# A transformer block on one core: steady projections, values and outputs on two 64-row halves of the array that change places, the context's last 64 channels doubled, the ends reordered

## The chip, the cores and the metric

One Trainium2 chip, one of its cores. The metric is the device time of one execution in microseconds (us), the median of several runs. All times below are us unless marked ns. TensorE multiplies, VectorE, ScalarE and GpSimdE work on elements, SyncE issues DMAs; each has a queue of its own and works through it in order.

## What is computed

For 4 samples of 512 tokens with 256 channels: self-attention over an adaptively normalised x (16 heads of 64, rotary positions on queries and keys), cross-attention to a context of 512 tokens with 192 channels, and a GELU MLP of width 1024. Cut to what matters:

```
def _attn(xq, ctx, wq, wkv, wo, bo):
    q = _heads(xq @ wq)
    k, v = jnp.split(ctx @ wkv, 2, axis=-1)
    k = _heads(k); v = _heads(v)
    q = _rope(q, sq, cq); k = _rope(k, sk, ck)
    a = jax.nn.softmax(jnp.einsum('bhnd,bhmd->bhnm', q, k) * DH ** (-0.5), axis=-1)
    o = jnp.einsum('bhnm,bhmd->bhnd', a, v)
    o = o.transpose(0, 2, 1, 3).reshape(xq.shape[0], xq.shape[1], MID)
    return o @ wo + bo

x = _attn(_adaln(x, cond, ...1), the same, sa_...) + x
x = _attn(_adaln(x, cond, ...1), _ln(context, ...), ca_...) + x      # context: 192 channels
x = gelu(_adaln(x, cond, ...2) @ ff_w1 + ff_b1) @ ff_w2 + ff_b2 + x
```

## The kernel before, in words

Every product is taken as three products of fp32r parts (high x high, high x low, low x high), so each operand exists as `_hi` and `_lo`. The attention is cut into 64 pairs of heads (`PAIRS`: 2 sublayers x 8 x 4 samples; a pair is one unit with two heads), two pairs make a quad (32 `QUADS`), and a quad has two jobs, its K and its Q projection (64 `JOBS`; job j belongs to quad j // 2, and even j is K). Quads 0 to 15 are self-attention (phase 0), 16 to 31 cross-attention (phase 1), whose K and V come from the context.

The loop on every engine runs over periods p = 0 to 63, with a hand-written order. On TensorE a period (L859 and on) holds: for i = 0 to 3 the scores of pair p (`score`, L777; lines L800 to L806, products on two 64-row halves of the array, one head each) and the raw scores whose maximum pair p+1 needs (`peak`, L810, products in L833, also two halves); the sums of pair p-1 (`total`, L843); the averages of pair p (`average`, L855); transposes for a norm in eleven of the periods (L717); the projection of job p+4 (`project`, L721, products in L701 to L703); V of a quad in odd periods (`project_v`, L743) or the output projection of a quad in even ones (`project_out`, L758). Here "period" numbers count from 0; the first scores stand at 46.7, and period 38 begins at 628.97.

A job has two results e = 0 and 1 (even and odd channels of the rotation), of 128 output rows x 512 tokens, in PSUM banks 3 and 4. Each is six products of 512 columns with all 128 rows of the array: two channel groups kt by three parts. With a context of 192 channels, kt holds 96 of them, so 96 rows are used. V and outputs are 24 products of 256 columns each, in banks 5 and 6 (r = 0 and 1). Averages and totals use all 128 rows and 64 columns of the array.

On VectorE a period holds: the four maxima of pair p+1 (L1037), `normalise` of pair p-1 (L1042 to L1047), layer norm statistics in some periods, `low_o` (L1051), the low part of q and k (L1055), the rope products of job p+4 (`rotate`, L1064, e = 0 and 1, which read the job's banks), and in even periods the addition of the outputs to x (`add_out`, L1080, r = 0 and 1). GpSimdE adds up probabilities (L409, L414) and finishes the rotation (L419, L420); SyncE then moves the rotated rows to the halves that q and k need (`land`) and moves the maxima (`land_max`). ScalarE takes the exponentials (L539), the inverse sums, context or x rows for a norm (`norm_rows`, L496), the high part of q and k (L553), weights (L532), `high_o` (L565), and copies V (L571).

Three waits of TensorE matter here (`side_free` waits for `o_added` of the outputs or `v_kept` of the values). `peak(g, 0)` writes banks 4 and 5, so it waits for the rope products of both e of the job that was projected one period ago, for `add_out(r=0)` or the copy of V, and for the high q and k. The output projection waits for `o_low` of the pair before, that is for `low_o`. The scores wait for maxima, low q and k, and `o_low` of two pairs before.

```
def peak(g, i):
    p = g - 1
    if i == 0:
        pe.wait_ge(qk_high, g + 1)
        if p >= 0 and is_job(p + 3):
            pe.wait_ge(roped, 2 * (p + 3) + 2)
...
    if i < 2:
        side_free(p - 1, i)
```

After the last period comes the MLP (`mlp`, L920 and on; `down` in L946), whose hidden blocks and down projections alternate, with one addition to x (L1156) and one store of 512 KB per sample.

## Time and profile before

| | |
|---|---|
| Median of 3 runs | 1118.23 (1118.04 to 1118.33) |
| Profiled execution, its own time | 1118.14 |
| Its span, first to last instruction | 1116.3 |
| Granted clock of TensorE, mean | 0.993 |
| TensorE busy | 1095.8 (98%) |
| VectorE busy | 852.1 (76%) |
| GpSimdE busy | 779.4 (70%) |
| ScalarE busy | 636.8 (57%) |
| The chain that ended last | 91% TensorE, 3% VectorE, 2% ScalarE, 2% DMA |

How to read it: busy times are unions over an engine's instructions, so two products that run at once count once. A matmul's shown length holds its way through the array (0.39 for 512 columns), while the next one starts 0.23 later; what a product costs is therefore read from the distance of the starts in the timeline. The form `64*128` behind `ps<-...` is the rows and columns of the array that an instruction uses. `x2` stands for two merged instructions. An entry in brackets is the engine's idle time ahead of the instruction and what ended it.

### The profile page before, as it was taken

What the parts mean: (1) busy time and instruction counts of PE and PEld (TensorE: products, weight loads), DVE (VectorE), ACT (ScalarE), POOL (GpSimd) and SP (SyncE); (2) the same over time, 40 slices, a digit from 0 to 9 for tenths busy, and PEclk for the clock granted to TensorE, in tenths of its full rate; (3) what the DMA queues carried; (4) which work ended last, traced back from release to release, by engine and by line L of the source; (5) the groups of instructions that cost most, each with busy time, mean ns of one, the idle gap of its engine ahead of it and who ended that gap; (6) DMA issues with size and microseconds to landing.
All of it is one profiled execution on the core that took longest, in us unless ns stands there. A gap on an engine that the chain in (4) does not pass through costs nothing.

```text
span 1116.3 us, 18288 instructions
## 1 busy us (share of the span) xinstructions
PE 1095.8 (98%) x6904; PEld 784.4 (70%) x6904; DVE 852.1 (76%) x1019; ACT 636.8 (57%) x895; POOL 779.4 (70%) x503
## 2 busy tenths in 40 slices
PE   8799999999999999999999999999999999989998
PEld 7567666677666776666776667776666776756997
DVE  5787887877787777888888777777877777777444
ACT  5475565665566555577665555555555545776521
POOL 3498887787778767789799766767777667765210
PEclk9899999999999999999999999999999999999999
DMA  5222121311231111211121112211131111300001
GB/s 169 80 51 68 28 53 39 90 30 30 53 77 38 39 38 21 72 39 39 29 63 38 39 39 55 56 24 35 38 72 39 38 30 30 114 1 1 20 19 38
DMA packets 59542, 52.31 MB, mean 47 GB/s; under 512 B 22976, under 2 KB 42432, under 8 KB 59200
## 3 DMA queue, kind: packets, MB, share of 16 engines
q1 hardware_dynamic: 57568, 49.57, 18.5%
q10 hardware_dynamic: 1888, 1.59, 0.5%
q8 instruction: 55, 0.90, 0.3%
q14 instruction: 31, 0.25, 0.1%
HBM read 15.22 MB, written 2.10 MB: 16 GB/s over the span
## 4 chain that ended last, share of the span: by engine, by line
PE 91%; DVE 3%; ACT 2%; DMA 2%; issue 1%; SPq 0%; POOL 0%; ACTq 0%; DVEq 0%; POOLq 0%
PE ps L855 18%; PE ps L701 12%; PE ps L702 11%; PE ps L703 11%; PE ps L800 6%; PE ps L843 6%; PE ps L833 5%; PE ps L806 5%; PE ps L802 5%; PE ps L804 5%; PE ps L946 4%; PE ps L717 1%; DMA x<-x_dram 1%; DVE lo L1055 0%; DVE tmp L1064 0%
## 5 line engine op out<-in xcount | busy, mean ns | idle before, releaser
L539 ACT ACTIVATE probs<-ps 128x1024 f32<-128x1024 f32 x256 | 262.5, 1027 | 203.2 <-PE ps L806 178.8
L1037 DVE TENSOR_REDUCE neg_max<-ps 128x2 f32<-128x1024 f32 x256 | 301.6, 1225 | 78.4 <-PE ps L833 78.4
L414 POOL TENSOR_TENSOR acc<-acc,probs 128x1024 f32<-128x1024 f32 x128 | 307.0, 2398 | 18.7 <-POOL acc L409 0.4
L855 PE MATMUL ps<-probs,v 128*64 128x512 f32 x1024 | 230.7, 592 | 0.0
L409 POOL TENSOR_TENSOR acc<-probs 128x1024 f32<-128x1024 f32 x64 | 153.1, 2392 | 74.8 <-ACT probs L539 74.8
L855 PEld LDWEIGHTS ps<-probs,v 128*64 128x64 f32 x1024 | 73.6, 137 | 145.7 <-issue 145.7
L419 POOL TENSOR_TENSOR eo<-tmp 128x512 f32<-128x512 f32 x62 | 87.6, 1413 | 111.8 <-DVE tmp L1064 111.5
L1064 DVE TENSOR_TENSOR tmp<-ps,rope 128x1024 f32<-128x1024 f32 x128 | 150.5, 1211 | 3.9 <-PE ps L703 3.2
L800 PE MATMUL ps<-max_rows,pick 64*128 64x512 f32 x512 | 109.6, 420 | 4.3 <-DVE o_lo L1051 2.7
L833 PE MATMUL ps<-hi 64*128 64x512 f32 x512 | 105.1, 401 | 5.2 <-ACT hi L553 2.9
L701 PE MATMUL ps<-xn_hi,w_hi 128*128 128x512 f32 x256 | 107.3, 419 | 2.1 <-DVE xn_lo L289 1.1
L806 PE MATMUL ps<-hi,lo 64*128 64x512 f32 x512 | 104.3, 397 | 0.0
L802 PE MATMUL ps<-hi 64*128 64x512 f32 x512 | 103.0, 393 | 0.0
L804 PE MATMUL ps<-lo,hi 64*128 64x512 f32 x512 | 102.8, 391 | 0.0
L703 PE MATMUL ps<-xn_hi,w_lo 128*128 128x512 f32 x256 | 102.2, 399 | 0.0
L702 PE MATMUL ps<-xn_lo,w_hi 128*128 128x512 f32 x256 | 101.7, 397 | 0.0
L1042 DVE SCALAR_TENSOR_TENSOR ps<-ps,inv 128x512 f32<-128x512 f32 x64 | 44.8, 700 | 71.7 <-ACT inv L547 71.7
L1055 DVE TENSOR_TENSOR lo<-lo,hi 128x1024 fp32r<-128x1024 f32 x64 | 95.8, 1497 | 0.0
L571 ACT COPY v<-ps 128x512 f32<-128x512 f32 x64 | 37.4, 588 | 100.4 <-PE ps L703 100.4
L833 PEld LDWEIGHTS ps<-hi 64*128 64x128 f32 x512 | 81.0, 306 | 18.1 <-ACT hi L553 3.3
L701 PEld LDWEIGHTS ps<-xn_hi,w_hi 128*128 128x128 f32 x256 | 48.6, 190 | 44.8 <-issue 35.4
L420 POOL TENSOR_TENSOR eo<-tmp 128x512 f32<-128x512 f32 x62 | 80.1, 1292 | 0.0
(117 smaller groups left out, 2248.9 us busy)
## 6 DMA issues: line engine op xcount, KB each, us to landing
lo<-eo SPq DMA_DIRECT2D x126, 256.0 KB, 3.2
w_raw<-pack_dram SPq DMA_DIRECT2D x16, 192.0 KB, 3.8
x<-x_dram SPq DMA_DIRECT2D x4, 512.0 KB, 7.4
w_raw<-pack_dram SPq DMA_DIRECT2D x8, 256.0 KB, 3.9
max_rows<-neg_max SPq DMA_DIRECT2D x128, 2.0 KB, 2.0
w_raw<-w_dram SPq DMA_DIRECT2D x2, 1024.0 KB, 5.4
out<-x SPq DMA_DIRECT2D x4, 512.0 KB, 2.9
ctx_in<-ctx_dram SPq DMA_DIRECT2D x4, 384.0 KB, 4.0
```

Of the source, the lines that this page charges most:

```text
L414: pool.tensor_tensor(acc[:, g % 2, :, :], acc[:, g % 2, :, :], probs[:, i, :, :], ALU.add).then_inc(added, 1)
L539: act.activation(probs[:, i, :, :], score_ps(i), ACT.Exp, scale=SCALE).then_inc(exped, 1)
L701: pe.matmul(out, a_hi, b_hi, start=first, stop=False)
L702: pe.matmul(out, a_hi, b_lo, start=False, stop=False)
L703: return pe.matmul(out, a_lo, b_hi, start=False, stop=last)
L800: pe.matmul(out[:, h, :], pick[half[h], :], max_rows[half[h], :], start=True, stop=False)
L802: pe.matmul(out[:, h, :], k_hi[half[h], cut], q_hi[half[h], :], start=False, stop=False)
L804: pe.matmul(out[:, h, :], k_hi[half[h], cut], q_lo[half[h], :], start=False, stop=False)
L806: mm = pe.matmul(out[:, h, :], k_lo[half[h], cut], q_hi[half[h], :], start=False, stop=True)
L833: mm = pe.matmul(out[:, h, :], hi[half, g % 2, 0, cut], hi[half, g % 2, 1, :], start=True, stop=True)
L855: mm = pe.matmul(av_ps[DH * h:DH * h + DH, :], v[:, u % 2, kt, c:c + DH], probs[:, kt, h, :], start=(kt == 0), stop=(kt == TT - 1))
L1037: dve.tensor_reduce(neg_max[:, g % 2, :, i], peak_ps(i), AX.X, ALU.max, negate=True).then_inc(maxed, 1)
```

## The change

Job projections from job 4 on, V from quad 1 on and outputs up to quad 30 are written as products of 64 rows. Each result is the sum of products on the upper and the lower half of the array, taken in two turns: in turn 0 the result e = 0 (or r = 0) uses rows 0 to 63 and e = 1 (or r = 1) rows 64 to 127, two instructions that may run side by side; in turn 1 they change places. A semaphore holds turn 1 back until turn 0 of the same result is complete. In a period, turn 0 of job, V and outputs comes first, then turn 1 of each.

The context is kept as 128 channels in kt = 0 and the last 64 channels twice, in rows 0 to 63 and in rows 64 to 127 of kt = 1. Turn 0 takes kt 0 and 1, turn 1 takes kt 0 alone: nine products for each half where twelve stood on 96 rows. Weights and norm columns of the context are loaded in that layout (11 DMAs for a context weight pack instead of 7), and `norm_rows` writes channels 128 to 191 a second time.

At the start: job 2 goes to banks 0 and 2 and ahead of `modulate(2)`, `turn(0)` goes from VectorE to GpSimdE, the split of norm 1 from GpSimdE to VectorE, `add_bias(0)` goes into period 0, the landing semaphore is split by half. At the end of attention: the sums of pair 60 go to bank 4, `low_o` comes before the statistics in period 61, the splitting of the MLP's weights moves. The last sample's final three down blocks run by pairs of token tiles, and additions and stores are halved.

```diff
+            def steps(turn, sparse):
+                return [(kt, part) for kt in range(KT if turn == 0 or not sparse else 1) for part in ((0, 0), (0, 1), (1, 0))]
+
+            def project_turn(j, turn):
+                u, k = j // 2, 1 - j % 2
+                w, b, phase = quad(u)
+                if turn == 0:
+                    pe.wait_ge(w_split, 4 * w + place[k] + 1)
+                    pe.wait_ge(ln_split, 2 * norm_of(C if k == 1 and phase == 1 else X, phase, b) + 2)
+                else:
+                    pe.wait_ge(half_projected, 2 * (j - 3))
+                on_ctx = k == 1 and phase == 1
+                a_ = (ctx_hi, ctx_lo) if on_ctx else (xn_hi, xn_lo)
+                todo = steps(turn, on_ctx)
+                for n, (kt, (wl, al)) in enumerate(todo):
+                    for e in range(2):
+                        half = halves[e ^ turn]
+                        c = slice(kt * 256 + e * 128, kt * 256 + (e + 1) * 128)
+                        mm = pe.matmul(job_ps(j, e), (w_hi, w_lo)[wl][half, k, c], a_[al][half, b, kt, :],
+                                       start=(turn == 0 and n == 0), stop=(turn == 1 and n == len(todo) - 1))
+                        if n == len(todo) - 1:
+                            mm.then_inc((half_projected, projected)[turn], 1)
...
+            def out_turn(u, turn):
+                w = quad(u)[0]
+                if turn == 0:
+                    pe.wait_ge(o_low, 2 * u + 2)
+                    pe.wait_ge(w_split, 4 * w + 4)
+                else:
+                    pe.wait_ge(half_out, 2 * u + 2)
+                todo = steps(turn, False)
+                for t in range(2):
+                    for n, (a, (ol, wl)) in enumerate(todo):
+                        for r in range(2):
+                            half = halves[r ^ turn]
...
-                if is_job(p + 4):
-                    project(p + 4)
-                if p in v_in:
-                    project_v(v_in[p], 0)
-                    project_v(v_in[p], 1)
-                if p % 2 == 0 and is_quad(u - 1):
-                    project_out(u - 1, 0)
-                    project_out(u - 1, 1)
+                for turn in range(2):
+                    if is_job(p + 4):
+                        project_turn(p + 4, turn)
+                    if p in v_in:
+                        value_turn(v_in[p], turn)
+                    if p % 2 == 0 and is_quad(u - 1):
+                        out_turn(u - 1, turn)
...
+                    if order[n][0] == C:
+                        act.activation(z[:, tt, DC:D], src[:, tt, 128:DC], ACT.Identity, bias=centre[:, tt:tt + 1],
+                                       scale=rstd[:, tt:tt + 1])
...
             def high_qk(g):
-                act.wait_ge(landed, 32 * (2 * (g // 2) + 2))
+                act.wait_ge(landed[g % 2], 16 * (2 * (g // 2) + 2))
...
         def job_ps(j, e):
-            return ps[:, 3 + e, :]
+            return ps[:, (0, 2)[e] if j == 2 else 3 + e, :]
...
+            project(2)
             modulate(2)
-            project(2)
             peak(0, 0)
             peak(0, 1)
+            modulate(3)
             peak(0, 2)
             peak(0, 3)
-            modulate(3)
-            project(3)
             norm(2, 0)
             norm(2, 1)
+            project(3)
...
-                if p in stats_in:
+                if p in stats_in and p != PAIRS - 3:
                     norm_stats(stats_in[p])
+                    norm_means(stats_in[p])
                 if is_pair(p - 1):
                     low_o(p - 1)
+                if p == PAIRS - 3:
+                    norm_stats(stats_in[p])
+                    norm_means(stats_in[p])
```

`value_turn` has the form of `out_turn`, with `v_ps(u, r)`, the normalised rows or the context on the left, and a sparse turn 1 on the context. The order on VectorE around the job (low part of q and k, rope products, additions) and the waits of `peak` on `roped`, `o_added` and `v_kept` are as they were.

## Rows read from the trace of the kernel before

**Rows 1.** The page's part 1: busy us, share of the span, instructions.

```profile
PE 1095.8 (98%) x6904; PEld 784.4 (70%) x6904; DVE 852.1 (76%) x1019; ACT 636.8 (57%) x895; POOL 779.4 (70%) x503
```

**Rows 2.** Windows, busy us of each engine (instructions), then clock: period 38.

```profile
628.97:644.03 15.06, 15.06 (x97) 10.44 (x96) 11.65 (x12) 8.45 (x11) 11.85 (x7) 1.00 0.15 36
```

**Rows 3.** Timeline of TensorE, start, length, line, operation: period 38 and after.

```profile
628.97 0.50 PE L800 MATMUL ps<-max_rows,pick 64*128 64x512 f32 x2
...
638.25 0.50 PE L701 MATMUL ps<-ctx_hi,w_hi 96*128 96x512 f32 x1
638.59 0.39 PE L702 MATMUL ps<-ctx_lo,w_hi 96*128 96x512 f32 x1
...
640.88 0.39 PE L703 MATMUL ps<-ctx_hi,w_lo 96*128 96x512 f32 x1
641.11 0.28 PE L701 MATMUL ps<-w_hi,o_hi 128*128 128x256 f32 x1
...
643.82 0.28 PE L703 MATMUL ps<-w_hi,o_lo 128*128 128x256 f32 x1
644.03 0.50 PE L800 MATMUL ps<-max_rows,pick 64*128 64x512 f32 x2
644.38 0.40 PE L802 MATMUL ps<-hi 64*128 64x512 f32 x2
...
645.08 0.39 PE L833 MATMUL ps<-hi 64*128 64x512 f32 x2
```

**Rows 4.** Timeline of VectorE in the same stretch.

```profile
639.05 0.69 DVE L1051 TENSOR_TENSOR o_lo<-ps,o_hi 128x512 fp32r<-128x512 f32 x1 [0.65 <-ACT o_hi L565]
...
640.96 2.34 DVE L1064 TENSOR_TENSOR tmp<-ps,rope 128x1024 f32<-128x1024 f32 x2
643.22 0.68 DVE L1080 TENSOR_TENSOR x<-ps,x 128x512 f32<-128x512 f32 x1
...
645.51 4.70 DVE L1037 TENSOR_REDUCE neg_max<-ps 128x2 f32<-128x1024 f32 x4 [0.68 <-PE ps L833]
```

**Rows 5.** Timeline of TensorE's weight loads where the scores begin.

```profile
644.03 0.19 PEld L800 LDWEIGHTS ps<-max_rows,pick 64*128 64x128 f32 x2
644.14 0.19 PEld L802 LDWEIGHTS ps<-hi 64*128 64x128 f32 x2
```

**Rows 6.** Groups by line and form: count, busy us, mean ns; products on the context.

```profile
L701 PE MATMUL ps<-w_hi,ctx_hi 96*128 96x256 f32 x128 | 36.4, 284 | 0.0
...
L701 PE MATMUL ps<-ctx_hi,w_hi 96*128 96x512 f32 x64 | 26.6, 416 | 0.0
```

**Rows 7.** Timeline of all engines: the first peak of period 33.

```profile
552.47 1.27 DVE L1080 TENSOR_TENSOR x<-ps,x 128x512 f32<-128x512 f32 x2
...
553.29 0.62 PE L833 MATMUL ps<-hi 64*128 64x512 f32 x2 [0.30 <-DVE x L1080]
553.72 0.42 PE L800 MATMUL ps<-max_rows,pick 64*128 64x512 f32 x2
```

**Rows 8.** Timeline of all engines: period 6, with context rows on ScalarE.

```profile
144.32 1.84 ACT L496 ACTIVATE z<-ctx_in,centre,rstd 128x192 f32<-128x192 f32 x4
...
146.47 0.49 PE L701 MATMUL ps<-xn_hi,w_hi 128*128 128x512 f32 x1
...
148.14 0.69 DVE L1051 TENSOR_TENSOR o_lo<-ps,o_hi 128x512 fp32r<-128x512 f32 x1 [1.53 <-ACT o_hi L565]
```

**Rows 9.** Windows, columns as in rows 2: a stretch ahead of period 0.

```profile
35.30:45.50 10.20, 8.99 (x28) 6.35 (x27) 8.21 (x14) 2.53 (x5) 2.58 (x3) 0.50 0.41 116
```

**Rows 10.** Timeline of TensorE: the first scores of period 62.

```profile
989.56 0.50 PE L800 MATMUL ps<-max_rows,pick 64*128 64x512 f32 x2 [2.73 <-DVE o_lo L1051]
```

More of the change, by code:

```diff
@@ L173, in build @@
         rotated = sem("rotated")
-        landed = sem("landed")
+        landed = [sem(f"landed{a}") for a in range(2)]
         qk_high = sem("qk_high")
@@ L603, in period @@
                     guess_rstd(stats_in[p])
+                if p == PAIRS - 2:
+                    for c in range(4):
+                        split_ffw(1, c)
                 if p in turned_in:
@@ new lines, in value_turn @@
+            def value_turn(u, turn):
+                w, b, phase = quad(u)
+                if turn == 0:
+                    pe.wait_ge(w_split, 4 * w + 3)
+                else:
+                    pe.wait_ge(half_valued, 2 * u)
+                a_ = (ctx_hi, ctx_lo) if phase == 1 else (xn_hi, xn_lo)
+                todo = steps(turn, phase == 1)
+                for t in range(2):
+                    for n, (kt, (al, wl)) in enumerate(todo):
+                        for r in range(2):
+                            half = halves[r ^ turn]
+                            cut = slice((2 * r + t) * 128, (2 * r + t + 1) * 128)
+                            mm = pe.matmul(v_ps(u, r)[:, t * D:(t + 1) * D], a_[al][half, b, kt, cut],
+                                           (w_hi, w_lo)[wl][half, 2, kt * 256:(kt + 1) * 256],
+                                           start=(turn == 0 and t == 0 and n == 0),
+                                           stop=(turn == 1 and n == len(todo) - 1), skip_group_check=True)
+                            if t == 1 and n == len(todo) - 1:
+                                mm.then_inc((half_valued, v_projected)[turn], 1)
@@ new lines, in out_turn @@
+            def out_turn(u, turn):
+                w = quad(u)[0]
+                if turn == 0:
+                    pe.wait_ge(o_low, 2 * u + 2)
+                    pe.wait_ge(w_split, 4 * w + 4)
+                else:
+                    pe.wait_ge(half_out, 2 * u + 2)
+                todo = steps(turn, False)
+                for t in range(2):
+                    for n, (a, (ol, wl)) in enumerate(todo):
+                        for r in range(2):
+                            half = halves[r ^ turn]
+                            cut = slice((2 * r + t) * 128, (2 * r + t + 1) * 128)
+                            mm = pe.matmul(side_ps[r][:, t * D:(t + 1) * D], (o_hi, o_lo)[ol][half, a, cut],
+                                           (w_hi, w_lo)[wl][half, 3, a * D:(a + 1) * D],
+                                           start=(turn == 0 and t == 0 and n == 0),
+                                           stop=(turn == 1 and n == len(todo) - 1), skip_group_check=True)
+                            if t == 1 and n == len(todo) - 1:
+                                mm.then_inc((half_out, o_projected)[turn], 1)
@@ L822, in peak @@
                     side_free(p - 1, i)
+                    if i == 0 and p == PAIRS - 2:
+                        pe.wait_ge(o_low, PAIRS - 3)
                     if g == 1 and i == 1:
@@ L1126, in _ @@
             rotate(0, 1)
-            turn(0)
             rotate(1, 0)
```

166 lines of the change are left out of this document (105 added, 61 removed).

## The prediction, made before the changed kernel was run

> **What bounds the kernel now.** First the busy shares of the page: TensorE is busy for 1095.8 of 1116.3 us, VectorE for 852.1 [rows 1]. A busy TensorE need not be the bound, so next the busy time of one regular period: all of its 15.06 us on TensorE, 11.65 on VectorE, at full granted clock [rows 2]. Then TensorE's timeline of that period, number 38, from 628.97 to 644.03 [rows 3]: four rounds of scores and peaks, the totals and averages, the job's twelve 512-column products from 638.25 on, the outputs' twenty-four 256-column products from 641.11 on, and at once the next scores. I call the start of the next scores T. The same period on VectorE shows what TensorE will wait for next [rows 4]: the two rope products of the job (from 640.96), then the first addition of outputs, which ends at 643.22+0.68 = 643.90, T-0.13. TensorE needs both at the first peak of the next period (the peak writes banks 4 and 5, the job's and the outputs'), which starts 1.05 us after T. So the addition lies 1.04 us ahead of need, if 0.14 is the time from its end to the peak; without an addition there is 0.6 more. TensorE sets the time, but its next releaser is 1 to 1.6 us behind. That spare time is what the change has to be held against.
>
> **The halves at equal speed.** A full 512-column product comes every 0.23 us (638.59 to 640.88 are ten steps), and a pair of 64-row products in the scores every 0.233 (644.38 to 645.08 are three): a pair costs what one full product costs [rows 3]. So splitting a full product into two halves gains nothing by itself; I cost it at nothing. For 256 columns the trace has full products alone, one every 0.118 (641.11 to 643.82 are 23 steps). There the pair needs two weight loads in 0.118. Where the array enters the scores, two loads start together at 644.03 and the next two at 644.14 [rows 5], so two half loads fit in 0.11. Bounds: 0.109 a pair if only the loads set it, and, if two halves could not load at once, 0.22. I take 0.118, as the row shows the two loads together. Sentences the rest can do without: the Trainium skill, "TensorE: Matmul & The Clock Gate", section "LDWEIGHTS (loading the stationary operand)", gives a load as columns over 1.2 GHz whatever its rows, 107 ns for 128 columns; in series two halves would need 0.213 us a pair. Its section "Part 3: Packing small matmuls — row/col tiling" lets loads overlap when the row group differs, and these rows side with that.
>
> **What leaves TensorE.** (a) Context: 192 channels as 64+64+64 take 9 steps where 96+96 take 12. The sixteen context K jobs ([rows 6]: 64 products of each part are 16 jobs of two halves e by two channel groups) save 3 x 0.23 = 0.69 each, 11.0 us. The sixteen V projections behind them (128 products of 256 columns of each part) save 6 x 0.12 = 0.72 each, 11.5 us. Together -22.6. (b) The change of row mode ahead of the scores goes: 643.82 to 644.03 is 0.21 where 0.118 is normal, and 644.03 to 644.38 is 0.35 where 0.233 is [rows 3], 0.20 in all. The change behind the averages stays, since 638.25 to 638.59 shows 0.34 for entering the full form, and entering the halves from the averages' 128x64 form costs as much by the row at 644.03. Periods 1 to 59 are 59; in nine of them transposes with all 128 rows stand ahead of the job, and the change only moves there. 50 x 0.20 = -10.0.
>
> **What comes onto the path: the job ends later.** Until now a job was finished before V or outputs began. Now the order is job turn 0, V or output turn 0, job turn 1, V or output turn 1, and both halves e of the job complete only at the end of turn 1. Behind the last job pair lie 0.23 plus twelve pairs of 0.118, so it starts at T-1.65. VectorE starts 0.43 after the start of the product that it waits for (645.08 to 645.51, [rows 3, 4]), that is at T-1.22 where it now starts at T-3.07 (640.96). Two rope products take 2.34: T+1.12. The first addition ends 2.94 behind the start of the rope products (643.90 less 640.96): T+1.72. The peak follows 0.14 later, at T+1.86, where TensorE would be ready at T+0.93 (four pairs, no mode change). The pipeline must fill again: after a wait the next pair comes 0.43 behind the peak, not 0.23. Both prices are read from the one place in the middle of the trace where this wait shows: the addition's first half ends at 552.47+0.68 = 553.15, the peak starts at 553.29, the next scores at 553.72 [rows 7].
> - Even periods 2 to 58 (outputs): 0.93+0.20 = 1.13 each, x29 = 32.8.
> - Odd periods 1 to 29 (V, full): peak at T+1.12+0.14 = T+1.26, so 0.33+0.20 = 0.53, x15 = 8.0.
> - Odd periods 31 to 59 (V on context): turn 1 of V is six pairs, the last job pair starts at T-0.95, the peak at T+1.96, so 1.23, x15 = 18.5.
> - Period 0 has a job and nothing beside it: its turns wait for each other (0.4) and all of the rope is exposed, some 2.4.
> - Three periods wait now already (that of [rows 7] for 0.7; with those ahead of the first peaks of periods 7 and 15 it is 2.0 in all, each the same kind): less 2.0.
> Sum +59.7. Queued behind the waiting peak are all later scores; ScalarE, VectorE and GpSimdE follow the scores and do not catch up for TensorE. GpSimdE's rotation and SyncE's landing DMAs shift with it; they have about 1 us to spare, and the split landing semaphore gives a little more.
>
> **Outputs ask earlier for o_lo.** Output turn 0 starts after six job pairs, at 638.25+0.34+5 x 0.23 = 639.74, where now it starts at 641.11. o_lo ends at 639.05+0.69 = 639.74 [rows 4], plus 0.14: about 0.18 with the refill, x21 = 3.8. Periods 6, 10, 14, 18 carry the context rows on ScalarE ahead of o_hi. In period 6 o_lo ends at 148.14+0.69 = 148.83 where turn 0 is due at 146.47+1.50 = 147.97 [rows 8], and the doubled rest adds four activations (0.46 each for 192 columns now; I take 1.0 for four of 64, between 0.5 and 1.8). That is 2.1 in two of them and 1.5 in two: 7.2. Periods 28 and 30 add 0.8, the lone output turns of period 62 0.4. Sum +12.2.
>
> **The ends.** At the start TensorE ran at half clock from 35.30 to 45.50 [rows 9], after it had waited for the first high q and k. Job 2 no longer waits for job 1's banks, the first rotation goes to GpSimdE, the second landing comes some 3 us sooner. It still waits for maxima, so some of the half clock stays: -3.5, between 0 and -7. At the end of attention o_lo comes ahead of the statistics; the 2.73 us wait at 989.56 [rows 10] shrinks by about 1.2 and with it a part of the slow products behind it: -2.0, between 0 and -3.5. The last addition and store in halves: -0.8. Sum -6.3. The added DMAs (context weights, norm columns) lie periods ahead of need and cost nothing; late, they would stop a job by their few us once for each of eight weight packs.
>
> **Sum.** Against the profiled execution's own 1118.14 us (the median shown is 1118.23, the same): +59.7+12.2-22.6-10.0-6.3 = +33.0, 1151 us. Per period: even 15.04 to 16.1 and odd 15.15 to 15.5 in the first half, about 15.5 both in the second.
>
> **Rivals.**
> 1. The wait is not exposed: VectorE's rope and addition do not end last at the first peak. Then the time is 1118.1-22.6-10.0-6.3, with 4 of the output wait left: 1083 us. It decides as soon as the rope products end before T+0.8. For it speaks that VectorE is idle a fifth of the time; against it that a late addition already stops a peak in [rows 7], and that nothing between the job and the peak is shortened. Chance 0.13.
> 2. The 256-column pairs don't keep 0.118, since four instructions must start in it where scores start four in 0.233. At 0.133 a pair this adds 24 x 0.015 x 60 = 22, of which the longer last turn hides about half of its share: some 1165. At 0.22, 24 x 0.10 x 60 = +147, less nearly all of the 60 of waits: about 1235. The first has a chance of 0.08, the second 0.05.
> 3. The change does not do what it says: the two halves do not run side by side, because something in the order of the turns keeps them apart. That is the heavy case of 2 in its effect, 1235 or more, and its chance is within that 0.05.
> The forecast itself (stall as worked out) has 0.74; within it the odd periods alone hold 26 us and the ends 7.
>
> **How the numbers follow.** If the odd periods' waits are absent, 1125; if the ends give nothing, 1157; with slightly slow pairs, 1165, with both 1172. The range 1122 to 1173 leaves out rival 1 and the heavy form of 2, 0.18. A measurement of this kernel can tell 0.2% (2.2 us) from no change. Faster 0.13 (rival 1); same 0.03, the low edge of the forecast where the waits were half as long; slower 0.84.
>
> **What would show it.** In the changed profile: first peaks of a period (now L833) with idle time before them put down to the output addition in even and the rope product in odd periods, some 0.7 and 0.1 to 0.8 us each; VectorE's rope starting about 1.2 us before the scores; products on the context in 9 steps instead of 12; no 0.35 gap behind the first score pair; pairs of 256 columns every 0.118. The prediction is wrong if the first peak comes 0.93 behind the scores' start, or if those pairs are far from 0.118.

## The result and the profile after

The changed kernel takes 1155.67 us (1155.33 to 1156.81, 4 runs) where the kernel before takes 1118.16 (1118.04 to 1118.33, 4 runs) beside it: ratio 1.0337, 95% interval 1.0324 to 1.0351. It is slower by 37.5 us. The profiled execution spans 1155.0 us where the kernel before spans 1116.3, 38.7 more, at a mean granted clock of 0.997; this execution (1156.81) was the slowest of the four, 1.1 above their median.

The page's busy times, and from its chain the shares by engine, answer [rows 1]:

```profile
PE 1086.5 (94%) x8824; PEld 768.7 (67%) x8824; DVE 849.7 (74%) x1023; ACT 636.2 (55%) x912; POOL 780.0 (68%) x503
...
PE 78%; DVE 11%; issue 7%; ACT 3%; DMA 1%; SPq 0%; POOL 0%; DVEq 0%; ACTq 0%; POOLq 0%
```

TensorE is busy for 9.3 us less than before, although it runs 1920 more instructions, and its share has fallen from 98 to 94%. The time that was added is idle time of TensorE. Its waits, by what ended them (engine, line, releaser: us in total, times, longest):

```profile
PE ps L934 <- DVE x L1194: 20.8, 25, 0.8
PE ps L934 <- DVE tmp L1177: 15.3, 20, 1.6
PE ps L834 <- DVE o_lo L1164: 7.7, 5, 2.1
PE ps L899 <- issue: 5.9, 4, 2.2
```

L934 is the peak, L1194 the addition of the outputs, L1177 the rope product, L834 an output turn, L899 the first product of the scores. Before, no wait of TensorE on the additions or rope products stood high enough to be one of these: the four largest were 2.9, 2.7, 2.2 and 1.2 us.

Period 36 is even (job and outputs), like period 38 of [rows 3]. Timeline of TensorE (start, length, line, operation) from its turn 0 on, over T = 643.17, the next period's start:

```profile
638.08 0.50 PE L796 MATMUL ps<-ctx_hi,w_hi 64*128 64x512 f32 x2
638.42 0.40 PE L796 MATMUL ps<-ctx_lo,w_hi 64*128 64x512 f32 x2
...
639.35 0.40 PE L796 MATMUL ps<-ctx_hi,w_lo 64*128 64x512 f32 x2
639.63 0.39 PE L834 MATMUL ps<-w_hi,o_hi 64*128 64x256 f32 x2
639.85 0.28 PE L834 MATMUL ps<-w_lo,o_hi 64*128 64x256 f32 x2
...
641.58 0.40 PE L796 MATMUL ps<-ctx_hi,w_lo 64*128 64x512 f32 x2
641.81 0.28 PE L834 MATMUL ps<-w_hi,o_hi 64*128 64x256 f32 x2
...
643.06 0.28 PE L834 MATMUL ps<-w_hi,o_lo 64*128 64x256 f32 x2
643.17 0.40 PE L899 MATMUL ps<-max_rows,pick 64*128 64x512 f32 x2
643.41 0.40 PE L901 MATMUL ps<-hi 64*128 64x512 f32 x2
...
645.11 0.63 PE L934 MATMUL ps<-hi 64*128 64x512 f32 x2 [0.84 <-DVE x L1194]
645.54 0.43 PE L899 MATMUL ps<-max_rows,pick 64*128 64x512 f32 x2
```

VectorE in the same stretch, which answers [rows 4]:

```profile
638.88 0.69 DVE L1164 TENSOR_TENSOR o_lo<-ps,o_hi 128x512 fp32r<-128x512 f32 x1 [0.65 <-ACT o_hi L596]
...
642.01 2.36 DVE L1177 TENSOR_TENSOR tmp<-ps,rope 128x1024 f32<-128x1024 f32 x2 [1.18 <-PE ps L796]
644.28 1.28 DVE L1194 TENSOR_TENSOR x<-ps,x 128x512 f32<-128x512 f32 x2
```

And the first peak behind an odd period of the second half (T = 658.63), which waits for the rope product itself:

```profile
658.12 2.36 DVE L1177 TENSOR_TENSOR tmp<-ps,rope 128x1024 f32<-128x1024 f32 x2 [1.78 <-PE ps L796]
...
660.58 0.62 PE L934 MATMUL ps<-hi 64*128 64x512 f32 x2 [0.86 <-DVE tmp L1177]
```

What the reader is to see: the last job pair starts at 641.58, 1.59 ahead of T, because turn 1 of the outputs still follows. VectorE starts on the job at T-1.16, where it started at T-3.07 before. The peak, ready at T+0.93, starts at T+1.94. The halves themselves cost nothing: twelve pairs of 256 columns lie between 641.81 and 643.17, 0.113 each (full ones before: 0.118); in the values of period 37 it is 0.118 a pair. Between 643.06 and 643.41 there is no gap for a change of row mode, while 0.34 still stands between the first two job pairs (638.08, 638.42).

One thing in this trace was not in the forecast. SyncE's queue in period 26 (start, length, line, operation):

```profile
470.91 1.22 SPq L358 DMA_DIRECT2D lo<-eo  x2
472.17 0.70 SPq L328 DMA_DIRECT2D w_raw<-pack_dram  x1
472.92 3.03 SPq L336 DMA_DIRECT2D w_raw<-pack_dram  x4
476.00 0.60 SPq L328 DMA_DIRECT2D w_raw<-pack_dram  x1
476.94 2.12 SPq L336 DMA_DIRECT2D w_raw<-pack_dram  x4
479.10 0.60 SPq L339 DMA_DIRECT2D w_raw<-pack_dram  x1
479.80 1.18 SPq L367 DMA_DIRECT2D max_rows<-neg_max  x2
```

Eleven weight transfers keep SyncE's queue for 7.6 us (472.17 to 479.80), and the transfer of the maxima that the next scores need stands behind them. TensorE was through with the period at 482.81 and the scores start at 484.06. In the kernel before the same place holds seven transfers, issued from 446.60 to 451.14.

### The profile page after: what moved, and what is told of

Read it like the earlier page. It is cut to its first block, busy times and chain, and to the rows that moved or that the text cites. A ratio compares the mean times of both kernels' runs of the same rounds, so it can differ in the third digit from the quotient of the medians.

```text
span 1155.0 us, 22188 instructions
## 1 busy us (share of the span) xinstructions
PE 1086.5 (94%) x8824; PEld 768.7 (67%) x8824; DVE 849.7 (74%) x1023; ACT 636.2 (55%) x912; POOL 780.0 (68%) x503
## 3 DMA queue, kind: packets, MB, share of 16 engines
q10 hardware_dynamic: 1776, 1.59, 0.4%
## 4 chain that ended last, share of the span: by engine, by line
PE 78%; DVE 11%; issue 7%; ACT 3%; DMA 1%; SPq 0%; POOL 0%; DVEq 0%; ACTq 0%; POOLq 0%
PE ps L958 17%; PE ps L796 14%; PE ps L934 7%; DVE tmp L1177 6%; PE ps L946 5%; PE ps L834 5%; PE ps L1048 4%; PE ps L899 4%; PE ps L814 4%; PE ps L905 4%; PE ps L903 4%; PE ps L901 4%; PE ps L737 2%; DVE x L1194 2%; PE ps L739 2%
## 5 line engine op out<-in xcount | busy, mean ns | idle before, releaser
L435 POOL TENSOR_TENSOR acc<-acc,probs 128x1024 f32<-128x1024 f32 x128 | 311.0, 2430 | 18.6 <-POOL acc L430 0.4
L1177 DVE TENSOR_TENSOR tmp<-ps,rope 128x1024 f32<-128x1024 f32 x126 | 148.7, 1220 | 104.3 <-PE ps L796 100.2
L444 POOL TENSOR_TENSOR eo<-tmp 128x512 f32<-128x512 f32 x63 | 90.1, 1431 | 198.2 <-DVE tmp L1177 198.2
L934 PE MATMUL ps<-hi 64*128 64x512 f32 x512 | 119.1, 443 | 40.2 <-DVE x L1194 20.8
L934 PEld LDWEIGHTS ps<-hi 64*128 64x128 f32 x512 | 85.1, 306 | 68.6 <-issue 61.1
L899 PE MATMUL ps<-max_rows,pick 64*128 64x512 f32 x512 | 107.2, 396 | 8.4 <-issue 5.9
L901 PE MATMUL ps<-hi 64*128 64x512 f32 x512 | 105.5, 392 | 0.0
L602 ACT COPY v<-ps 128x512 f32<-128x512 f32 x64 | 34.4, 590 | 107.4 <-PE ps L814 107.4
L1168 DVE TENSOR_TENSOR lo<-lo,hi 128x1024 fp32r<-128x1024 f32 x64 | 88.7, 1387 | 0.0
L445 POOL TENSOR_TENSOR eo<-tmp 128x512 f32<-128x512 f32 x63 | 81.3, 1291 | 0.0
L834 PE MATMUL ps<-w_hi,o_hi 64*128 64x256 f32 x496 | 71.9, 287 | 7.8 <-DVE o_lo L1164 7.7
L1164 DVE TENSOR_TENSOR o_lo<-ps,o_hi 128x512 fp32r<-128x512 f32 x64 | 44.2, 690 | 46.9 <-ACT o_hi L596 46.9
L796 PE MATMUL ps<-xn_hi,w_hi 64*128 64x512 f32 x352 | 74.3, 419 | 0.1
L946 PE MATMUL ps<-acc,ones 128*64 128x512 f32 x256 | 69.0, 617 | 1.4 <-POOL acc L435 0.8
```

The costliest lines, as they stand in the source:

```text
L435: pool.tensor_tensor(acc[:, g % 2, :, :], acc[:, g % 2, :, :], probs[:, i, :, :], ALU.add).then_inc(added, 1)
L796: mm = pe.matmul(job_ps(j, e), (w_hi, w_lo)[wl][half, k, c], a_[al][half, b, kt, :], start=(turn == 0 and n == 0), stop=(turn == 1 and n = ...
L899: pe.matmul(out[:, h, :], pick[half[h], :], max_rows[half[h], :], start=True, stop=False)
L901: pe.matmul(out[:, h, :], k_hi[half[h], cut], q_hi[half[h], :], start=False, stop=False)
L934: mm = pe.matmul(out[:, h, :], hi[half, g % 2, 0, cut], hi[half, g % 2, 1, :], start=True, stop=True)
L1177: dve.tensor_tensor(tmp_of(j)[:, e, :, :], job_ps(j, e).unsqueeze(1).broadcast_to([128, 2, N]), rope[:, :, :], ALU.mult).then_inc(roped, 1)
```

## Experiments

All were run beside the kernel before, three rounds each, and the four kernels of one batch on one chip: 1118.57 us (e1 to e4), 1118.54 (e5, e6, e7, e9) and 1118.46 (e8, e10, e11, e12) for the kernel before.

### e1: the order of the turns without the halves

The kernel before, with full products, but job and side (values or outputs) cut in two parts by kt, which take the places of the turns.

```diff
-                if is_job(p + 4):
-                    project(p + 4)
...
+                for kt in range(KT):
+                    if is_job(p + 4):
+                        project_part(p + 4, kt)
+                    if p in v_in:
+                        value_part(v_in[p], kt)
```

> The kernel before, all products full, with nothing changed but the order on TensorE: first channel group of the job, first group of V or outputs, second group of the job, second group of V or outputs, e and r interleaved as in the change. Theory (the late end of the job costs, not the halves): the job's last product starts at T-1.97, the rope ends at T+0.80, the first addition at T+1.40, the first peak at T+1.54 instead of T+1.05 in even periods, 0.5 plus 0.2 of refill, 29 times: 20 us; the odd periods' peak would be due at T+0.94 and waits for nothing; outputs ask earlier for o_lo, 8 us. Time 1146, between 1136 and 1156. Rival (the products in halves are what is slow, the order is free): 1118, within 3 us of the kernel before.

Measured: 1148.96 us (1147.93 to 1149.89), ratio 1.0271 (1.0256 to 1.0286). Two of TensorE's waits:

```profile
PE ps L876 <- DVE x L1122: 11.2, 29, 0.4
...
PE ps L762 <- DVE o_lo L1093: 2.6, 6, 0.7
```

The order alone, without a single half product, makes the kernel before 30 us slower. The 29 even periods are there, each with its wait for the addition. The rope products start at T-1.56 and end at T+0.80. The waits by name are only 11.2 of the 30 us, and the rest is found in the distances of the starts. The first peak behind an even period stands at T+1.56 to T+1.60 instead of T+1.02 to T+1.05, more than 0.5 later where 0.36 to 0.43 is named, and the next pair follows it by 0.43 instead of 0.23: the odd periods, which hold this peak, are some 0.77 longer (15.94 against 15.17 in the second half), 22 us in 29 of them. The even ones are some 0.24 longer (15.30 against 15.06), 7 us, mostly in two places without any named idle time: the pair behind the first peak comes after 0.30 instead of 0.23, and the first output product, which starts 0.06 behind the end of `o_lo`, is followed by the next after 0.34 instead of 0.24.

### e2 and e3: the job finished sooner

e2 runs both turns of the job and only then the turns of the side; e3 keeps the job's turns apart but splits the side's turn 0 by token tile, so that only its second part and turn 1 lie behind the job.

```diff
                 for turn in range(2):
                     if is_job(p + 4):
                         project_turn(p + 4, turn)
+                for turn in range(2):
                     if p in v_in:
                         value_turn(v_in[p], turn)
```

> The changed kernel with the two turns of the job one right behind the other, then the two turns of V or outputs. Theory: no first peak waits for the rope or an addition any more (-59), nearly no output turn waits for o_lo (-10); each of the two changes of halves in a period now waits for itself, 0.36 us as in period 0 of the changed kernel (53.31 to 53.80 and the longer step behind it, less two normal steps), 59 x 0.72 = +43. Time 1130, between 1120 and 1138. Rival (the late job is not the cause, half products are): the waits between turns only add, 1155.7 + 43 = 1199.

> The changed kernel with turn 0 of V or outputs cut in two: its first half stands between the turns of the job, its second half behind the job, then turn 1. The job's last pair starts 0.7 + 0.37 us earlier before the next scores. Theory: rope ends at T+0.03, the first addition at T+0.63 (context V: rope at T+0.75), all just before the peak wants them: -59; one wait between turns per period, 59 x 0.37 = +22; waits for o_lo stay. Time 1119, between 1112 and 1128. Rival (half products are what is slow): 1155.7 + 22 = 1177.

Measured: e2 1144.40 (1143.59 to 1144.67), ratio 1.0231 (1.0214 to 1.0248); e3 1135.67 (1135.42 to 1138.82), ratio 1.0159 (1.0144 to 1.0174). Both are faster than the change, as the theory has it, and both miss the forecast on the same side, by 14.4 and 16.7 us. The trace of e2 says why. VectorE, then TensorE, at the end of period 38 (T = 667.79):

```profile
664.89 2.36 DVE L1178 TENSOR_TENSOR tmp<-ps,rope 128x1024 f32<-128x1024 f32 x2
668.06 1.29 DVE L1195 TENSOR_TENSOR x<-ps,x 128x512 f32<-128x512 f32 x2 [0.81 <-PE ps L834]
```

```profile
667.79 0.40 PE L899 MATMUL ps<-max_rows,pick 64*128 64x512 f32 x2
...
668.90 0.63 PE L934 MATMUL ps<-hi 64*128 64x512 f32 x2
669.33 0.43 PE L899 MATMUL ps<-max_rows,pick 64*128 64x512 f32 x2
```

The rope products now end at 667.25, 0.54 ahead of T, and don't stop anything. But in the turn order both halves r of the outputs complete together at the end of the period, so VectorE idles 0.81 us and the first addition starts only at 668.06 (before: 643.22, 0.81 ahead of T). The peak starts at T+1.11 instead of T+0.93, and the pair behind it at +0.43: 0.37 in each of 29 even periods, 10.7 us. Behind the odd periods the peak is on time (T+0.94), but the pair behind it comes 0.43 later too, 0.2 times 30, 6 us. Together 16.7, about the two misses. So there is a second cause beside the late job: **the turns finish both r together and last**, where the old order finished r = 0 halfway. The traces show it; no run undoes it by itself.

### e8: is it the copy of the values in the odd periods?

e3 with half of the first copy of the values, from the third quad on; the other half is left out.

```diff
-                act.copy(v[:, u % 2, 2 * r:2 * r + 2, :],
-                         v_ps(u, r).rearrange("p (t d) -> p t d", t=2)).then_inc(v_kept, 1)
+                if u < 2 or r == 1:
...
+                else:
+                    act.copy(v[:, u % 2, 0, :], v_ps(u, r)[:, 0:D]).then_inc(v_kept, 1)
```

> As e3_side_split, but ScalarE copies only half of the first half of the values (256 of 512 columns) from the third quad on; that part of the values is left out. The copy then ends about 0.3 us earlier. If the 0.43 us between the first peak pair and the next in the odd periods of e3_side_split come from that copy releasing the next pair too late for PE to run on (0.2 us each, 29 times), they fall back to 0.23: about 1130 us (1128.5 to 1132). Rival: the copy has nothing to do with it, or PE's own restart after the peak's wait does it; then it stays at 1135.7.

Measured: 1134.09 us (1130.73 to 1135.01), ratio 1.0134 (1.0118 to 1.0150), beside 1.0159 (1.0144 to 1.0174) of e3: the intervals overlap and the medians differ by 1.6, where 6 were expected. Read by periods, it is half an answer. Behind odd periods of the first half the pair behind the peak comes after 0.23 to 0.24 instead of 0.42 to 0.43: there the copy is the releaser. In the second half it comes after 0.36 to 0.38 instead of 0.43, so something else follows right behind the copy, and what that is stays open. Part of the gain is given back by later rope products in even periods (periods 8, 12, 16 and 20: peak at T+1.32 instead of T+1.10).

### e4: half of a rope product less

From job 4 on the rope product of e = 1 is computed for one of its two parts only; the rest of it is left out.

```diff
+                else:
+                    dve.tensor_tensor(tmp[:, 1, 1, :], job_ps(j, 1), rope[:, 1, :], ALU.mult).then_inc(roped, 1)
```

> The changed kernel with one of the four rope products of each job from job 4 on left out (the second operation covers 512 instead of 1024 elements, so keys and queries are rotated wrongly). VectorE needs 0.54 us less between the end of a job and the first peak. Theory: every first peak that waits comes 0.54 earlier, in odd periods of the first half only until it waits no more (0.31, and 0.2 of refill): 29 x 0.54 + 14 x 0.5 + 15 x 0.54 = 31 us. Time 1125, between 1119 and 1131. Rival (these waits are covered by something that ends as late): 1155.7, no change.

Measured: 1128.58 us (1127.45 to 1129.14), ratio 1.0088 (1.0073 to 1.0103). The two waits at the peak have fallen from 20.8 and 15.3 to:

```profile
PE ps L934 <- DVE x L1197: 7.6, 25, 0.3
PE ps L934 <- DVE tmp L1181: 6.1, 16, 1.1
```

Shortening VectorE's work for each job by 0.53 us takes 27.1 us off the kernel. VectorE is busy for only 74% of the span of the changed kernel, and yet its 0.53 us are worth 0.45 in each of the 60 jobs on average, since this chain ends last there (least behind the odd periods of the first half, where the peak moves by 0.31, from T+1.24 to T+0.93, and then waits no more). That VectorE's chain causes the waits is thereby shown.

### e9: the context's norm rows behind the values' copy

```diff
-                if p in rows_in_period:
+                if p in rows_in_period and order[rows_in_period[p]][0] == X:
...
+                if p in rows_in_period and order[rows_in_period[p]][0] == C:
+                    norm_rows(rows_in_period[p])
```

> The changed kernel with one edit: the context's norm_rows stands behind the copy of the values on ScalarE instead of ahead of it. If the waits for o_lo in periods 6, 10, 14 and 18 (2.2, 1.7, 2.2 and 1.7 us, the rows name o_lo: 7.7 and 1.6 us) come from ScalarE being late by it, they vanish: about 1148.5 us (1147 to 1151), and the row for o_lo is under 1 us. Rival: o_lo waits for VectorE's own queue, then the time stays at 1155.7.

Measured: 1148.60 us (1147.43 to 1149.35), ratio 1.0267 (1.0250 to 1.0284), 7.1 us less than the change. In the changed kernel ScalarE's queue in period 6, then the outputs' first turn:

```profile
146.03 0.43 ACT L525 ACTIVATE z<-ctx_in,centre,rstd 128x64 f32<-128x64 f32 x1
146.36 0.53 ACT L527 ACTIVATE z<-ctx_in,centre,rstd 128x192 f32<-128x192 f32 x1
...
150.56 0.57 ACT L596 CAST o_hi<-ps 128x512 fp32r<-128x512 f32 x1
```

```profile
151.91 0.39 PE L834 MATMUL ps<-w_hi,o_hi 64*128 64x256 f32 x2 [2.07 <-DVE o_lo L1164]
```

With the edit o_hi is cast ahead of the eight activations, and TensorE's row for o_lo at an output turn is gone from its waits.

### e5 and e12: the weight transfers a period later, and a period earlier

e5 issues half of a context layer's transfers where the change issues all, and half one period later. e12 issues the first half one period earlier instead.

```diff
-                if p % 8 == 1 and p // 8 < NP - 1:
+                if p % 8 < 2 and 0 < p and p // 8 < NP - 1:
                     w = p // 8
                     sp.wait_ge(w_split, 4 * w + 4)
-                    load_weights(w + 1)
+                    load_weights(w + 1, first=p % 8 == 0 or p == 1, last=p % 8 == 1)
```

> The changed kernel with one edit: the context weights of a layer are issued by SyncE in two periods instead of one. If the 5.9 us of issue idle in periods 26, 34, 42 and 50 come from eleven weight transfers standing ahead of the transfer of the maxima on SyncE's queue, that idle goes, and each of the four periods has a wait for the first peak back (1.13 each, 4.5 together): about 1154.3 us (1153.5 to 1155.5), issue idle at L899 under 1 us. Rival: the idle comes from elsewhere (the landing of the maxima itself), then it stays at 5.9 and the time at 1155.7.

> The changed kernel with one edit: half of a layer's weight transfers one period earlier, the rest where they were (e5_loads_spread moved half of them a period later, and ScalarE then waited for w_raw 24.4 us in all). SyncE then has six transfers at most ahead of the maxima. If the 5.9 us of issue idle come from eleven transfers standing ahead of the maxima, the idle is under 2 us, and the first-peak waits of those four periods are back: 1154.3 us (1153 to 1156). Rival: the landing of the transfers, not their issue, is what delays the maxima; then the time stays at 1155.7 with 5.9 us of issue idle.

Measured: e5 1165.76 (1164.07 to 1166.98), ratio 1.0423 (1.0407 to 1.0438), 10.1 us more than the change; e12 1189.19 (1188.32 to 1191.12), ratio 1.0634 (1.0619 to 1.0650), 33.5 us more. Both expectations failed, each at the other end of the same buffer. In e5 the idle time before the scores of periods 27, 35, 43 and 51 is gone, and the waits for the additions have come back (23.8 us in 29 places, 20.8 in 25 before). But ScalarE, whose splitting of the weights has a fixed place in its queue, stands still for what is now late, 24.4 us in seven places (period 35):

```profile
622.88 1.03 ACT L588 CAST hi<-lo 128x1024 fp32r<-128x1024 f32 x1
627.92 0.71 ACT L563 CAST w_hi<-w_raw 128x256 fp32r<-128x256 f32 x2 [4.01 <-DMA w_raw<-pack_dram]
```

Behind that cast stand o_hi and the values' copy. In e12 it is SyncE that stands still, since `w_raw` isn't free yet (the layer before is split until then), and the maxima stand behind it:

```profile
193.06 2.59 SPq L360 DMA_DIRECT2D lo<-eo  x2
204.91 0.93 SPq L324 DMA_DIRECT2D w_raw<-pack_dram  x2
205.94 1.17 SPq L369 DMA_DIRECT2D max_rows<-neg_max  x2
```

TensorE's idle time before scores rises from 5.9 to 25.5 us, in six waits of 3.2 to 7.1 us. That is 19.6 of the 33.5. Much of the rest is TensorE's clock: in the period behind each of the six waits the granted clock is 0.83 to 0.91, and these periods are 1.0 to 2.4 us longer than the same ones of the change without a stall, 8 us together, though no wait for VectorE is named at their first peak. The window of period 34, behind the longest wait, with the columns of [rows 2]:

```profile
616.75:634.75 18.00, 18.00 (x135) 13.02 (x136) 10.95 (x11) 11.88 (x17) 9.49 (x4) 0.83 0.26 65
```

Behind the change's own four waits (1.0 to 2.2 us) the granted clock stays at 1.00.

So the place of these transfers has hardly any room on either side: the buffer comes free late in the period before the one in which the change issues them, and ScalarE wants them in the one behind it. That the eleven in a row cause the 5.9 us of idle time is shown by e5, where they are split and it is gone; what that is worth in time is not, since no run has taken them away without another loss.

### e6: the halves undone, the rest of the change kept

```diff
-                for turn in range(2):
-                    if is_job(p + 4):
-                        project_turn(p + 4, turn)
...
+                if is_job(p + 4):
+                    project_whole(p + 4)
+                if p in v_in:
+                    value_whole(v_in[p])
```

> The changed kernel with the halves undone: projection, values and outputs are full products of 128 rows again in the old order (job first, then values and outputs, one product of the period after another, not taking turns); what stays of the change are the doubled context rest, the reordered ends and the added weight transfers. If the turns and the halves alone carry the loss, what is left is the kernel before with the gain at the start (-1.7 as the changed kernel's trace shows), half as many context products of the rest with the wait for norm_rows of the context (-2.4 and +3.2), and the four waits for o_lo (periods 6, 10, 14 and 18, together +7 at most): about 1122.5 us (1117 to 1126), and the waits for the first peak of a job near 0. Rival: the added weight transfers or the reordered ends carry 10 us and more of the loss; then it is over 1130.

Measured: 1107.07 us (1106.57 to 1109.93), ratio 0.9904 (0.9889 to 0.9919): faster than both kernels, 48.6 us faster than the change, and 15 us faster than I expected. In `project_whole` and `value_whole` only the context's last 64 channels still run as halves side by side; everything else is a full product in the old order. A job on the context (period 38, and the start of the next scores):

```profile
636.65 0.49 PE L793 MATMUL ps<-ctx_hi,w_hi 64*128 64x512 f32 x2
636.98 0.39 PE L793 MATMUL ps<-ctx_lo,w_hi 64*128 64x512 f32 x2
637.21 0.40 PE L793 MATMUL ps<-ctx_hi,w_lo 64*128 64x512 f32 x2
637.70 0.50 PE L802 MATMUL ps<-ctx_hi,w_hi 128*128 128x512 f32 x1
...
641.82 0.28 PE L813 MATMUL ps<-w_hi,o_lo 128*128 128x256 f32 x1
642.02 0.49 PE L968 MATMUL ps<-max_rows,pick 64*128 64x512 f32 x2
```

Three pairs at 0.233 do what six products of 96 rows did; the step from 637.21 to 637.70 is the wait of the full products for these halves with the change of row mode, 0.26 more than 0.23. The part behind the averages is 0.41 us shorter than before in even periods and 0.52 in odd ones; some of that is lost again where the values on the context end and the scores begin (the pair behind the first peak of even periods comes after 0.43 instead of 0.23), and two steady periods take 29.45 us where they took 30.23. My expectation had the context at -2.4, which was simply too little: 0.78 for each of some fourteen pairs of periods is 11. And the o_lo waits come to 2.1 us, not 7: the old order asks for o_lo 1.4 us later. The loads stop only period 34 here, since job and landing, and with them SyncE's queue, are about 2 us earlier against the scores than in the change.

### e7, e10 and e11: more from the doubled rest, and its price by itself

e7 takes e6, puts the rest of the values ahead of the job (its wait then lies under the job), e9's edit, and e5's splitting of the transfers. e10 has e12's splitting in place of e5's. e11 is e10 with one index changed, so that both products of a pair use the same 64 rows (the values in the same way):

```diff
-                            mm = pe.matmul(job_ps(j, e), (w_hi, w_lo)[wl][halves[e], k, 256 + e * 128:384 + e * 128],
-                                           a_[al][halves[e], b, 1, :], start=(n == 0), stop=False)
+                            mm = pe.matmul(job_ps(j, e), (w_hi, w_lo)[wl][halves[0], k, 256 + e * 128:384 + e * 128],
+                                           a_[al][halves[0], b, 1, :], start=(n == 0), stop=False)
```

> As e6_whole, but the steady context rest of the values is also computed as half pairs ahead of the job (its wait then lies under the job), the context weight pack of each layer is issued in two periods instead of one, and the context's norm_rows stands behind the copy of the values on ScalarE. If the waits for o_lo come from norm_rows standing ahead on ScalarE and the issue idle from the eleven weight transfers in one period, both go: about 1107 us (1102 to 1114), below the kernel before. Rival: pairs of 64 rows next to full products cost a change of row mode of 0.2 us each time and the doubled rest gains nothing: 1116 to 1122.

> As e7_rest_first, but the weight transfers of a layer are spread to the earlier side: half of them one period before, the rest in the period in which the changed kernel issues all. In e7_rest_first the later half reached ScalarE's splitting late (ScalarE waits for w_raw, and the periods 3, 11, 19, 27, 35, 43 and 51 and those behind them are 12 us longer together than their neighbours). If that is all that e7_rest_first lost, the time is about 1099 us (1097 to 1102). Rival: the transfers disturb the periods wherever they stand; then 1107 to 1111, no better than e6_whole.

> As e10_best, but the context rest is not side by side: both products of a pair use the lower 64 rows, one after another. Order, waits and transfers stay the same. If two products on different 64-row halves run at the same time and two on the same half do not, each of 16 key projections adds 3 x 0.233 us and each of 15 value projections 6 x 0.117 us: 21.7 us, about 1120.5 us (1118 to 1123). Rival: the gain of e6_whole comes from the shorter order and not from the halves side by side; then it is within 2 us of e10_best.

Measured: e7 1110.62 (1110.32 to 1111.95), ratio 0.9933 (0.9918 to 0.9948); e10 1134.35 (1132.56 to 1135.94), ratio 1.0147 (1.0130 to 1.0163); e11 1158.39 (1155.85 to 1161.04), ratio 1.0357 (1.0338 to 1.0376). e7 pays for its late transfers (ScalarE waits 26.6 us for `w_raw` in seven places), e10 for its early ones (23.9 us of TensorE's idle time before scores, six times): in both the splitting lost more than the rest gained. Both were wrongly foreseen, by the cause that e5 and e12 show.

e11 against e10: 24.0 us by the medians, 21.7 expected. Both carry the stalls of the early transfers, so the difference is nearly that of the one edit. What is above the forecast fits the clock: behind their first wait (3.2 us in e10, 3.3 in e11) the granted clock was 1.00 in e10 and 0.84 in e11, and period 10 took 15.05 and 17.52 us. Values on the context in e10, then in e11:

```profile
638.06 0.28 PE L847 MATMUL ps<-w_hi,ctx_lo 64*128 64x256 f32 x2
638.18 0.28 PE L847 MATMUL ps<-w_hi,ctx_hi 64*128 64x256 f32 x2
```

```profile
646.41 0.40 PE L847 MATMUL ps<-w_hi,ctx_lo 64*128 64x256 f32 x2
646.65 0.40 PE L847 MATMUL ps<-w_hi,ctx_hi 64*128 64x256 f32 x2
```

On two row halves a pair comes every 0.12, on one half every 0.24. Steady periods of the second half are some 0.7 us longer each (14.64 and 14.70 become 15.36 and 15.40), which for 31 projections is the 21.7. That settles rival 3: the halves do run side by side. (The Trainium skill says so of tiles in different row groups, "TensorE: Matmul & The Clock Gate", "Part 3: Packing small matmuls — row/col tiling"; these two rows agree.)

## Why the prediction was right

**The main step held, in its place and its size.** The rope products were to start at T-1.22 and end at T+1.12. They start at T-1.22 and end at T+1.13 in odd periods of the first half, and start at T-1.16 and end at T+1.20 in even ones of the second. The first peak behind a period:
- even (outputs): forecast T+1.86, measured T+1.92 to T+1.94;
- odd, first half: forecast T+1.26, measured T+1.23 to T+1.25;
- odd, second half: forecast T+1.96, measured T+1.94 to T+1.95.

With 0.43 to the next pair in each, as [rows 7] had it for one place. e1 shows that this comes from the order, e4 that VectorE's chain is what ends last, and e2 and e3 that an earlier job takes it away in part. Rival 1 (1083 us) and rival 2 (slow pairs) have nothing left: pairs of 256 columns take 0.113 to 0.118, not 0.133.

**The rows for the halves and the context held.** Pairs at 0.233 and 0.113 to 0.118, no gap for the mode ahead of the scores, 0.34 still behind the averages; jobs on the context in nine steps.

**o_lo.** Periods 6 and 14 were to lose 2.1 and periods 10 and 18 1.5: the part behind the averages is 2.2 and 1.7 us longer there than in periods 2 to 4. e9 takes out 7.1 us where the term was 7.2. In steady periods the term held too, though the trace names no idle time there. In period 36 `o_lo` ends at 638.88+0.69 = 639.57 and the output turn starts 0.06 later: 0.28 behind the last job pair instead of 0.23, and the next pair comes after 0.22 instead of 0.113. That is 0.15 to 0.16, forecast 0.18, and it is so in all 21 periods of the term; where `o_lo` ends early (periods 32 and 34) the steps are 0.23 and 0.12. Periods 28 and 30 lose 0.45 together, forecast 0.8.

**Where the terms were off**, by the starts of the scores:
- Start: the scores of period 2 start at 75.09 against 76.80, 1.7 earlier. The terms were -3.5 and +2.4 for period 0. The start gains 5.2 up to the scores of period 1 (55.29 against 60.49), and the exposed rope of job 4 gives 3.5 of it back. Each was 1 to 2 us too small, and the sum is right to a microsecond.
- Periods 2 to 59 add 40.1 us (the scores of period 60 start at 999.93, before at 961.53), where the terms for them come to 36.0. About 2.0 of the 4.1 is the first peak behind the 29 even periods, 0.06 to 0.08 later than forecast; the rest is the next point.
- The step that failed is **"the added DMAs ... cost nothing; late, they would stop a job"**. They were not late, and they stopped no job. They stand in SyncE's queue ahead of a transfer that isn't theirs. Periods 26, 34, 42 and 50 are 1.2 to 2.3 us longer than like periods near them, 6.5 together; the periods behind them are 1.1 shorter each, 4.5 together, because rope and addition catch up meanwhile. So 5.9 us of idle time cost about 2. I had asked when the weights are needed, and not what is queued behind them.
- **The end of attention and the tail** were to give 2.8 us. With the terms that also fall behind the scores of period 60 (+1.2 for the wait that period 59 leaves, -0.7 for the last values on the context, +0.4 for o_lo in period 62) the sum had -1.9 there; measured is +0.3, 155.1 us against 154.8. The wait of [rows 10] did shrink, from 2.73 to 1.55, and periods 61 and 62 are 0.5 shorter together; period 60 is 0.6 longer, as its two terms say; and the halved additions and stores show no gain: from the scores of period 63 to the end it is 111.6 against 111.4. In e6, whose period 59 leaves no wait, this last stretch takes 153.6. The ends as a whole are worth less than I took.

In the profiled executions the difference is 38.7 where the sum had 33.0. Of these 5.7, some 2 are the transfers, 2.2 the ends, 2.0 the even first peaks, and 0.6 came back at the start. By the medians the difference is 37.5 and the miss 4.5: the mechanism and its size held, and the misses did not hide one another: only the small one at the start points the other way.

**What I did not see at all** is the second cause of e2 and e3. The forecast spoke of the late job; that both r complete together costs 10.7 us once the job is early, and the late pair behind the odd first peaks 6 more. In the change it is covered by the longer wait, so it was no error of the sum. But whoever had mended the change by the forecast alone (move the job ahead) would have gained some 14 to 17 us less than forecast, as e2 and e3 did.

**Left open:** what follows the values' copy in e8's second half; the gain of e6 with e9's edit and the rest of the values ahead of the job, but with the transfers left alone. By e7's periods that are free of stalls (15.05 us for period 6 against e6's 16.06, 29.3 for two steady ones against 29.45) I estimate that it would be some 4 us faster than e6. It wasn't run.

## What to carry to other kernels

Two products on the two row halves cost what one full product costs, so splitting a full product gains nothing and can only move its end; halves pay where the rows would otherwise be empty, as for the 64 left-over channels. There the pairs side by side are worth 24 us against the same products one after another (e11 against e10); against the old form on 96 rows e6 keeps some 11 of a kernel of 1107, since the change of row mode and the wait between halves and full products take their share. Cutting several results into turns makes all of them complete at the end: write down for every result when the next engine gets it, and hold that against the moment at which its bank is wanted again. And for every DMA that is added, look at what is queued behind it on the issuing engine and when its buffer comes free, not only at when its data are needed.

## What the runs showed of the hardware that I had not expected

- Half pairs of 256 columns come every 0.113 us in the outputs (641.81 to 643.17, twelve steps), a little closer than full products of 256 columns (0.118), and every 0.118 in the values (655.11 to 656.53, twelve steps). Their weight loads start every 0.11, two at a time.
- A wait that is released just in time costs too: in e3 the trace shows no idle time at the pair behind the first peak of odd periods, and it comes 0.2 us late. With a shorter copy (e8, first half) the 0.2 are gone. The output turns behind `o_lo` lose 0.15 to 0.16 in the same way.
- SyncE's queue needed 7.6 us for eleven weight transfers, 0.6 to 0.8 us each; two landings take 1.2.
- A long wait of TensorE also costs clock. Behind e12's waits of 3.2 to 7.1 us the granted clock fell to 0.50, the lower of its two levels (1.2 instead of 2.4 GHz), for part of the next period (210.74 to 211.74 in period 10, 618 to 622 in period 34). Behind one wait of 3.2 us in e10 it did not fall, so no run here says from which length on it does.
